# Pass one of a sparse graph kernel with three turns to a panel in place of five

**Trace summary.** One profiled execution on the slowest core, in us unless ns is written; L12 is line 12 of the kernel. 1 busy time (PEld: TensorE's weight loads), 2 busy tenths in 40 slices (PEclk: granted clock), 3 DMA queues, 4 the chain that ended last, 5 costly groups with the idle time before them and its releaser, 6 DMA issues.

```text
span 379.7 us, 7977 instructions
## 1 busy us (share of the span) xinstructions
PE 236.3 (62%) x2674; PEld 198.0 (52%) x2674; DVE 222.1 (58%) x964; ACT 116.1 (31%) x309; POOL 169.5 (45%) x180
## 2 busy tenths in 40 slices
PE   6996233167394855948558198780566977769630
PEld 2895132166393845938548095550354755547430
DVE  2232525547769798788988987647324665434330
ACT  3142131211213514435135344044312432433211
POOL 0000005738128275283753838200677777777600
PEclk9998555555576665766758589786689698988955
DMA  7999999999999999999931213000123133332201
GB/s 230 427 420 314 419 420 427 396 425 415 391 401 416 417 413 395 420 414 401 404 111 44 51 37 83 6 28 24 38 51 82 51 82 84 76 82 75 77 1 32
DMA packets 28387, 86.19 MB, mean 227 GB/s; under 512 B 4034, under 2 KB 16835, under 8 KB 20163
## 3 DMA queue, kind: packets, MB, share of 16 engines
q1 hardware_dynamic: 10418, 69.44, 44.8%
q0 software_dynamic: 4608, 9.74, 9.6%
q10 hardware_dynamic: 13330, 6.62, 6.2%
HBM read 79.37 MB, written 6.42 MB: 226 GB/s over the span
## 4 chain that ended last, share of the span: by engine, by line
DMA 29%; PE 19%; POOL 17%; DVE 14%; issue 13%; ACT 2%; ACTq 1%; DVEq 1%; SPq 1%; POOLq 0%
DMA s_ring<-adj_cols 18%; POOL s_gathered L350 17%; DMA s_gathered<-scaled_rows,s_idx 6%; PE s_ps_att L511 5%; DMA s_gathered<-table_rows,s_idx 4%; PE s_ps_att L572 2%; PE s_ps_att L432 2%; PE s_ps_words L442 1%; DMA s_w_sb<-w_t 1%; DVE s_top L785 1%; PE s_ps_edge L423 1%; PE s_ps_slot L453 1%; DVE s_spread L864 1%; PE s_ps_slot L423 1%; DVE s_stats L1021 1%
## 5 line engine op out<-in xcount | busy, mean ns | idle before, releaser
L350 POOL DMA_INDIRECT s_gathered<-table_rows,s_idx x72 | 70.4, 977 | 139.2 <-DMA table_rows<-s_table 59.2
L350 POOL DMA_INDIRECT s_gathered<-scaled_rows,s_idx x72 | 69.8, 969 | 49.4 <-DVE s_idx L1073 27.8
L395 PE MATMUL s_ps_words<-s_pack_w,s_ring 128*128 128x9 bf16 x1024 | 32.5, 168 | 34.1 <-DMA s_ring<-adj_cols 32.3
L395 PEld LDWEIGHTS s_ps_words<-s_pack_w,s_ring 128*128 128x128 bf16 x1024 | 29.6, 102 | 38.7 <-DMA s_ring<-adj_cols 33.9
L572 PE MATMUL s_ps_att<-s_select,s_gathered 128*128 128x256 f32 (+1 forms) x144 | 33.2, 383 | 20.0 <-DMA s_gathered<-scaled_rows,s_idx 20.0
L572 PEld LDWEIGHTS s_ps_att<-s_select,s_gathered 128*128 128x128 f32 x144 | 26.4, 211 | 28.7 <-DMA s_gathered<-scaled_rows,s_idx 25.6
L511 PE MATMUL s_ps_att<-s_gathered,s_select 128*128 128x132 f32 x240 | 39.1, 337 | 1.0 <-DVE s_gathered L972 1.0
L511 PEld LDWEIGHTS s_ps_att<-s_gathered,s_select 128*128 128x128 f32 x240 | 37.7, 247 | 2.0 <-DVE s_gathered L972 2.0
L453 PE MATMUL s_ps_slot<-s_by_slot,s_select 128*128 128x64 f32 x240 | 31.9, 298 | 2.3 <-DVE s_by_slot L907 2.3
L453 PEld LDWEIGHTS s_ps_slot<-s_by_slot,s_select 128*128 128x128 f32 x240 | 31.4, 215 | 2.5 <-issue 2.5
L317 POOL TENSOR_SCALAR s_select<-s_cst,s_edge_data 128x256 f32<-128x256 f32 (+1 forms) x32 | 29.2, 928 | 0.3
(11 more groups left out here) (149 smaller groups left out, 466.5 us busy)
## 6 DMA issues: line engine op xcount, KB each, us to landing
s_ring<-adj_cols SPq DMA_DIRECT2D x64, 1024.0 KB, 7.8
table_rows<-s_table ACTq DMA_DIRECT2D x4, 544.0 KB, 13.4
scaled_rows<-s_scaled ACTq DMA_DIRECT2D x8, 256.0 KB, 2.5
out<-s_result ACTq DMA_DIRECT2D x8, 256.0 KB, 2.4
s_gathered<-table_rows,s_idx POOLq DMA_INDIRECT x72
s_gathered<-scaled_rows,s_idx POOLq DMA_INDIRECT x72, 2.5
s_cst<-consts SPq DMA_DIRECT2D x1, 213.0 KB, 2.5
s_w_sb<-w ACTq DMA_DIRECT2D x1, 64.0 KB
```

The source lines that it names most:

```text
L350: pool.indirect_dma_start(out=gathered[:, half, c, 0:width], out_offset=None, in_=source, in_offset=bass.IndirectOffsetOnAxis(ap=idx[:, ha ...
L395: ins = nc.tensor.matmul(ps_words[:, bank, place * GROUP:(place + 1) * GROUP], lhsT=values[:, b, j * P:(j + 1) * P, 1], rhs=pack_w[:], sta ...
```

**Old kernel.**

- median of 3 runs: 381.11 us (379.09 to 385.27)
- profiled execution: 381.54 us, span 379.7 us
- PE (TensorE) busy: 236.3 us, 62%
- DVE (VectorE) busy: 222.1 us, 58%
- POOL (GpSimd) busy: 169.5 us, 45%
- ACT (ScalarE) busy: 116.1 us, 31%

**Reference program.**

```python
x = layernorm(x + L0(x, adj, W0, a_l, a_r))     # x 4096 x 128 f32, adj 4096 x 4096 f32
x = layernorm(x + L1(x, adj, W1, b))            # adj is 0 or 1, one entry in 2048 is 1

def L0(H, A, W, a_l, a_r):                      # attention over neighbours, 4 heads of 32
    mask = (A + eye(n)) > 0
    Wh = (H @ W.T).reshape(n, 4, 32)
    e = einsum('nhd,hd->nh', Wh, a_l)[:, :, None] + einsum('nhd,hd->nh', Wh, a_r).T[None]
    e = where(e >= 0, e, 0.2 * e)
    e = where(mask[:, None, :], e, -inf)
    out = einsum('nhm,mhd->nhd', softmax(e, axis=2), Wh).reshape(n, 128)
    return elu(out)

def L1(X, A, W, b):                             # graph convolution
    A2 = A + 2 * eye(n)
    dis = rsqrt(sum(A2, axis=1))
    return relu(((A2 * dis[:, None] * dis[None, :]) @ X) @ W.T + b)
```

**Modification.** Pass one is put in another order. After the turn that finds a panel's keys and hands them out (q), one turn (q + 1) does slots, maximum, shifts, weights and attention sums, and VectorE and ScalarE divide, normalize and write it in q + 2. On TensorE the panel q + 1 is packed within turn q: four loads before `hand_out(q)`, four between `slots(q - 1)` and `shifts(q - 1)`. On VectorE `find`, the selection matrices (`pick`, split off from `slot`), `place` and the attention of q - 2 are interleaved; then come `slot(q - 1)` with `index(q)`, and then `greatest(q - 1)` and `weigh(q - 1)`, each alone. `hand_out` has two more waits. The warming matmuls at the end of pass one are 24, 8 and 4 in place of 14 and 4 a panel. ScalarE's blocks are the same in another order. The hardware loops are gone: all turns of both passes are written out. No instruction of the computation is added or left out.

```diff
@@ -298,24 +298,14 @@
         block = ctx.enter_context(nc.Block())
-        def pipeline(eng, turn, stages):
-            peeled = 4 if stages > 1 else 2
-            for q in range(peeled):
-                turn(q, q % 2, [k for k in range(stages) if q - k >= 0])
-            with eng.Fori(peeled // 2, PANELS // 2) as u:
-                for half in range(2):
-                    turn(2 * u + half, half, list(range(stages)))
-            for q in range(PANELS, PANELS + stages - 1):
-                turn(q, q % 2, [k for k in range(stages) if q - k < PANELS])
         def choose(eng, half, c, row, done):
             lo, hi = TILES_OF[c][0] * P, (TILES_OF[c][-1] + 1) * P
             eng.tensor_scalar(select[:, half, c, 0:hi - lo], cst[:, C_ROWS + lo:C_ROWS + hi], row, None, ALU.is_equal)\
                 .then_inc(done, 1)
+        FIND, PLACE, INDEX, SLOT = 4 * TILES + 14, 4, 7, 3
+        MAX, WEIGH, ATT, NORM = 7, 1, 6, TILES + 4
         @block.sync
         def _(sp):
...
@@ -355,26 +345,23 @@
             pool.wait_ge(table_stored, 16 * BLOCKS // STORED)
-            def turn(q, half, now):
+            for q in range(PANELS):
+                half = q % 2
                 pool.wait_ge(idx_ready, q + 1)
                 wait(pool, att_summed, q - 1)
                 gather(table_rows, TAB, half, rows_gathered[half], None)
                 for c in range(SHARE):
                     choose(nc.gpsimd, half, c, edge_data[:, half, c, ROW:ROW + 1], share_ready)
-            pipeline(pool, turn, 1)
             pool.wait_ge(att_summed, PANELS)
             for half in range(2):
                 pool.wait_ge(scaled_free[half], 16 + 16 * PANELS // 2)
...
@@ -475,6 +462,8 @@
             def hand_out(q, half):
+                pe.wait_ge(vec_find, FIND * q + FIND)
+                pe.wait_ge(vec_place, PLACE * q + PLACE)
                 pe.wait_ge(spread_ready, TILES * q + TILES)
                 wait(pe, edges_saved, q)
                 for c in range(CHUNKS):
...
@@ -513,40 +502,34 @@
                                                start=(c == WINDOW[j][0]), stop=(c == WINDOW[j][1] - 1))
                 ins.then_inc(att_summed, 1)
-            def turn(q, half, now):
-                past = 1 - half
-                def some(loads):
-                    if 0 in now:
-                        for k in loads:
-                            pack(q, k)
-                last = isinstance(q, int) and q > PANELS
-                if 3 in now:
-                    if last:
-                        pe.wait_ge(words_summed, WBANKS * PANELS)
-                    slots(q - 3, past)
-                    if last:
-                        keep_warm(14)
-                some(range(0, 4))
-                if 1 in now:
-                    firsts(q - 1)
-                if 3 in now:
-                    shifts(q - 3, past)
-                    if last:
+            for k in range(LOADS):
+                pack(0, k)
+            for q in range(PANELS + 1):
+                half, past = q % 2, (q + 1) % 2
+                fresh, packs, old = q < PANELS, q + 1 < PANELS, q > 0
+                if fresh:
+                    firsts(q)
+                if packs:
+                    for k in range(0, 4):
+                        pack(q + 1, k)
+                if fresh:
+                    hand_out(q, half)
+                if not packs:
+                    pe.wait_ge(words_summed, WBANKS * PANELS)
+                if old:
+                    if not fresh:
+                        keep_warm(24)
+                    slots(q - 1, past)
+                if packs:
+                    for k in range(4, LOADS):
+                        pack(q + 1, k)
+                if old:
+                    if not packs:
+                        keep_warm(8)
+                    shifts(q - 1, past)
+                    if not packs:
                         keep_warm(4)
-                some(range(4, 6))
-                if 1 in now:
-                    hand_out(q - 1, past)
-                some(range(6, LOADS))
-                if 3 in now:
-                    add_up(q - 3, past)
-            pipeline(pe, turn, 4)
+                    add_up(q - 1, past)
             pe.wait_ge(bad_ready, 1)
             nc.tensor.matmul(bad_out, lhsT=bad_row[:], rhs=cst[:, C_ROWS:C_ROWS + 1], start=True,
...
-            def turn(q, half, now):
-                past = 1 - half
-                if 0 in now:
-                    words(q)
-                if 4 in now:
-                    p = q - 4
-                    act.wait_ge(scaled_free[half], 8 * (p - half) + 16)
-                    act.wait_ge(mean_ready, p + 1)
-                    for j in range(TILES):
-                        nc.scalar.activation(scaled[:, half, j, :], att[:, half, j, :], ACT.Identity,
-                                             scale=rstd_dis[:, j:j + 1], bias=off_mean_dis[:, j:j + 1])\
-                            .then_inc(scaled_ready, 1)
-                    act.wait_ge(scaled_ready, TILES * p + TILES)
-                    act.dma_start(scaled_rows.rearrange("(b p) d -> p b d", p=P)[:, tiles(p), :],
-                                  scaled[:, half, :, :]).then_inc(scaled_free[half], 16)
-                    for j in range(TILES):
-                        nc.scalar.activation(hidden[:, one(TILES * p + j), :], att[:, half, j:j + 1, :], ACT.Identity,
-                                             scale=rstd[:, j:j + 1], bias=off_mean[:, j:j + 1])\
-                            .then_inc(hidden_ready, 1)
-                if 3 in now:
-                    p = q - 3
-                    act.wait_ge(att_ready, p + 1)
-                    nc.scalar.activation(att_exp[:], att[:, past, :, :], ACT.Exp).then_inc(att_exp_done, 1)
-                    act.wait_ge(moments_ready, TILES * p + TILES)
-                    nc.scalar.activation(log_var[:], moments[:, :, 1], ACT.Ln, bias=eps[:, 0:1]).then_inc(act_stat, 1)
-                    act.wait_ge(act_stat, p + 1)
-                    nc.scalar.activation(rstd[:], log_var[:], ACT.Exp, scale=-0.5).then_inc(rstd_done, 1)
-                if 2 in now:
-                    act.wait_ge(self_ready, q - 1)
-                    nc.scalar.activation(self_prob[:, half, :, :], row_max[:, half, :, :], ACT.Exp)\
-                        .then_inc(self_exp, 1)
-                if 0 in now:
-                    distances(q, [0])
-                if 2 in now:
-                    act.wait_ge(score_ready, q - 1)
-                    nc.scalar.activation(edge_p[:], edge_s[:, 2, :, :], ACT.Exp).then_inc(score_exp, 1)
-                if 0 in now:
-                    distances(q, range(1, TILES))
-                    root_degree(q)
-                if 0 in now:
-                    act.wait_ge(edges_spread, q + 1)
-                    wait(act, share_ready, SHARE * (q - 1))
-                    nc.scalar.activation(edge_data[:, half, :, :], edge_out, ACT.Copy).then_inc(edges_saved, 1)
...
+            words(0)
+            for q in range(PANELS + 2):
+                half, past = q % 2, (q + 1) % 2
+                if q < PANELS:
+                    distances(q, range(TILES))
+                    root_degree(q)
+                if q >= 2:
+                    elu_exp(q - 2, half)
+                    deviation(q - 2)
+                    send(q - 2, half)
+                if q < PANELS:
+                    edges(q, half)
+                if q >= 2:
+                    keep(q - 2, half)
+                if 1 <= q <= PANELS:
+                    self_edge(q - 1, past)
+                    edge_probs(q - 1)
+                if q + 1 < PANELS:
+                    words(q + 1)
             for half in range(2):
                 act.wait_ge(scaled_free[half], 16 + 16 * PANELS // 2)
-            def turn(q, half, now):
-                past = 1 - half
-                if 0 in now:
+            for q in range(PANELS + 2):
+                half, past = q % 2, (q + 1) % 2
+                if q < PANELS:
                     wait(act, agg_done, q - 1)
                     for j in range(TILES):
                         nc.scalar.activation(scaled[:, half, j:j + 1, :], hidden[:, one(TILES * q + j), :], ACT.Copy,
                                              scale=dis[:, one(TILES * q + j)]).then_inc(now_ready, 1)
-                if 2 in now:
+                if q >= 2:
                     p = q - 2
                     act.wait_ge(moments2_ready, TILES * p + TILES)
                     nc.scalar.activation(log_var[:], moments[:, :, 1], ACT.Ln, bias=eps[:, 0:1]).then_inc(act_stat2, 1)
...
@@ -895,12 +891,17 @@
                      nc.vector.tensor_copy(all_row[:, one(q), :], data[:, :, ROW].unsqueeze(1)))
                 assert taken() == INDEX, ("INDEX", taken())
+            def pick(q, half):
+                wait(dve, att_summed, q - 1)
+                for c in range(SHARE, CHUNKS):
```

(75 more changed lines are left out.)

**After the run.** Run time went up by 6.5%.

The changed kernel takes 405.58 us (median of 4 runs, 403.66 to 411.53) against 380.1 us for the kernel before (378.56 to 385.27): the ratio is 1.065, with a 95% interval of 1.057 to 1.073. It is slower by 25 us. The profiled execution took 403.66 us, its span is 401.8 us.

The account below looks back on a forecast made before the run. The prediction took VectorE's work plus its unfilled waits to set pass one's turn, 28 us. Its sum was 381 + 27 - 3 = 405 us, stated as 400 because some waits might overlap better; range 380 to 416.

Parts of the forecast that it names:

- The old limit: Pass one before: 23.6 us a turn, set by the chain through the gather and the sums that free its buffer.
- What then sets the turn is VectorE: Pass one after the change: VectorE's work plus waits, 20 + 8 = 28 us a turn.
- The single waits: VectorE's unfilled waits in each turn of pass one, listed one by one, about 8 us together.
- VectorE's wait for slots: Pass one, each turn: slots take 3.5 us on TensorE, partly under index, so VectorE waits 1 us.
- packs and shifts: Pass one, each turn: four packs of 1.0 us between slots and shifts, less what greatest covers, and shifts: 3 us.
- The edge copy: Pass one, each turn: VectorE waits 1.3 us for the edge copy, behind ScalarE's send.
- the first matmul behind the sums: Pass one, each turn: VectorE waits about 1.5 us for the first matmul behind the old sums.
- The exponentials and short links: Pass one, each turn: VectorE waits 1 us for exponentials and short links.
- The next panel's keys can't be looked for earlier: Pass one: find of the next panel can't move forward, since its last packs stand behind the same slots; no size given.
- The places: Pass one: find of panel 2 near 88 us, find of panel 7 at 228 in place of 201, 27 us later.
- a balance of 0: Behind find of panel 7: last gather 2 us sooner, shorter warming gives 2, warming before last slots takes it back.
- The rival: Pass one: VectorE's 20 us overlap the waits, turns follow the stream at 21 us, 371 us; faster by over 2%: 0.13.

**Why the prediction was right in its time, and too narrow on what sets the turn.**

The forecast was 400 us within 380 to 416, slower; its plain sum was 405, and 5 us were taken off because some waits might overlap better than counted, which no row of its own bore out, and they didn't. Measured were 405.6 us. That the sum came so near is in part luck: the turns cost 29.7 us in place of the 27 said, the stretch behind them gained 5.7 in place of 0, and pass two gained 1.9 in place of the 3 in the sum.

**Main cause.** A panel's slots, maximum, shifts, weights, sums, attention and normalization now follow one another inside one turn, and TensorE and VectorE hand them back and forth in one ring of 28.6 us, where the turn before was 23.4 us. In the ring shown in the trace, TensorE holds 13.8 of 29.4 us, 6.65 of them for the slots at a granted clock of 0.50. VectorE holds 12.4, of which some 4 are work for other panels that its order puts in between. With the slots' operands cut to 16 bits, which brought them to 0.96 us and left VectorE's work alone, the kernel took 392.7 us: half of the 25 us was gone. With the old order and the loops written out it took 377.9 us, so the cost belongs to the new order as a whole. Its two added waits ahead of the hand-out were not tried alone, but the ring does not pass through them. The other half of the 25 us is read from the ring and was given back by no run, but for the 4 us that interleaving the next find with maximum and weights gained.

**The old limit: borne out.** The prediction read the old turn from two gathers 47.3 us apart, a loop through the gather and the sums that free its buffer, and said that the change takes it apart. (It gave the gather 17 us from its first issue to the landing; its rows give 16.2.) After it, GpSimd waits for indices (14.2 us before a gather) and no longer for sums. When four selection matrices of a panel were moved from VectorE to GpSimd in the kernel before, VectorE was busy 1.0 us less a turn and only waited longer for the gathered rows (7.8 us in the turns from 106 to 203 us, 2.5 before). The turn stayed at 23.6 us. The time rose by 1.2%, for the last slots, behind the turns, had to wait for GpSimd.

**"What then sets the turn is VectorE": too narrow.** The estimate was 20 us of work and 8 us of waits, 28 us. Work was 19.9, waits and gaps 8.9, the turn 28.6 to 28.8. (The 21.5 of 24 us that it named for VectorE was its fullest stretch; over four old turns it was 20.1 of 23.6.) Such a sum comes out right for any engine that takes part in every step of a serial ring, and it doesn't say that the engine's work is the lever. The slots, on TensorE, were the larger one: shortened by 5.7 us they took 2.8 us off the turn, with VectorE as busy as ever. When VectorE itself was relieved of 0.9 us a turn in the changed kernel, by the same move of four matrices to GpSimd, the turn fell by 0.3 us, and the wait behind the sums grew by 0.6. (The time stayed at 405.5 us, since the last slots waited for GpSimd there too.)

**The single waits: two mis-sized, and they cancel.** That these two errors offset each other is luck. For VectorE's wait for slots the prediction had 1 us, from 3.5 us on TensorE partly under index. It measured 3.1, since slots took 6.65 us. The 3.5 had been read from a turn in which the sums stood straight ahead of them and the clock was at 1.00; the new order puts 7.9 idle us and the hand-out in their place. For packs and shifts the prediction had 3 us; it was 0.6. It took a row of 32 pack matmuls, 0.99 us, for one load, but a load is 16: the four loads behind slots are 64 matmuls and took 1.9 us, and they were over before VectorE's maximum, 2.2 us, was. The edge copy (1.3 us said, 1.5 measured) and the first matmul behind the sums (1.5 said, 0.9 measured) were near. The exponentials and short links took 1.6 us where 1 was said. That makes 7.7 us of waits, as many as predicted, and 1.2 us of small gaps on top.

**"The next panel's keys can't be looked for earlier": borne out.** The prediction's reason was that the next panel's last packs stand behind the same slots. Where find was interleaved with maximum and weights while the packs stayed where they were, the turn grew to 35.7 us and the kernel took 450.6 us. With the packs ahead of the hand-out as well, that reason was gone: the turn was 27.0 us and the kernel took 401.2 us.

**The places.** Find of panel 7 was forecast at 228 us, 27 us later; it came at 230.4, 29.7 later. Behind it the prediction saw a balance of 0, and this term was mis-sized: 5.7 us were gained. The last gather starts 21.3 us after find in place of 24.5 (2 us sooner were said, 3.2 came). From the end of the last slots to the last shifts pass 2.2 us in place of 5.2, with 8 warming matmuls between them in place of 14 (2 us said, 3.0 came). The last slots themselves took 3.5 us in place of 4.5, at a granted clock of 1.00 in place of 0.76. Only 1.2 us were lost, from the gather to these slots, where the prediction had counted 4 for the warming ahead of them. That warming ran at full clock in 5.1 us and ended at 267.7 us, and GpSimd's last selection matrices, which the slots also need, ended at 267.8. The slots began at 267.9, so the trace gives the warming no part of this loss that GpSimd would not have caused alone. Pass two gained 1.9 us, within the 1 to 3 said; that this is the doing of the missing loops is not shown.

**The rival** was a turn of 21 us at the pace of the stream, 371 us. It needed VectorE's waits to overlap with its work. In a ring in which each step stands behind the last they mostly can't: find laid beside maximum and weights took 1.6 us off the turn, and with slots at 0.96 us it was still 25.9 us.

**What to carry to other kernels.**

A software pipeline with fewer stages has fewer things at hand to fill waits: draw the ring of one turn across all engines before shortening it, and count what each engine holds of it. The busy time of the busiest engine plus its waits gives the length of such a turn, but only the ring says which work is worth removing. Read a trial by its stretches and not by its total alone: here one gained 4.5 us up to the last find and lost as much and more behind it, and the total did not move. When TensorE's work is moved, take its durations from rows behind the same kind of neighbour: work that followed a busy stretch at full clock can take nearly twice as long behind an idle one (6.65 us in place of 3.5 here).

**What the runs showed of the hardware beyond what was expected.**

Warming matmuls did not keep their clock over a pause. With 28 of them ahead of the hand-out the clock was at 1.00 during their last 3 us and at 0.50 in the slots that began 4.6 us behind them, which took 6.6 us; with 44 the slots took between 3.5 and 6.6 us in different turns of one run.

With four more selection matrices a panel on GpSimd, some VectorE instructions that stayed took longer: the one selection matrix left there took 0.71 us in place of 0.32. The cause is open.

Turns written out straight in place of two-turn loops on every engine gained 1.1% (0.3 to 1.8%) in the kernel before.
